# A graph layer on one core: two banks for the zones of the passes, zones placed a unit later, steps of 8 gathered tiles or none, 14 dense sets for 12

## The chip, the core and the metric

The kernel runs on one core of a Trainium2 chip. The metric is the device time of the whole program in microseconds (us); the median of three runs is quoted. One more execution was profiled; it is the one the rows below come from.

The core has a matrix engine (TensorE, in rows PE for the matmuls and PEld for the loads of their stationary operand), VectorE (DVE), ScalarE (ACT), GpSimd (POOL) and SyncE (SP), each with its own instruction stream; they meet at semaphores. Matmuls write PSUM, which has 8 banks of 512 float32 columns on 128 partitions.

## The reference

One layer of a graph network on 6,250 nodes of 256 features and 200,000 edges, sorted by destination:

```python
xn = layernorm(x)
neigh_mean = segment_sum(xn[src], dst) / max(degree, 1)
gnn = l2_normalize(relu(concat([xn, neigh_mean]) @ W + b))
q, k, v = split(xn @ Wqkv)                    # 8 heads of 32
mix = layernorm((softmax(q) * s) @ (softmax(k over nodes)^T v) @ Wout) * gamma
x = x + gnn + mix
t = layernorm(x)
x = x + t + sum over the 2 best of 8 experts of weight_e * (gelu(t @ w1[e] + b1[e]) @ w2[e] + b2[e])
```

## The kernel before, in words

**Edges.** With 32 edges a node on average, edge tile t (128 edges) belongs to about 4 nodes. The 1,563 edge tiles are summed in two ways. The first 264 of them (12 *sets* of 22) are *dense*: TensorE builds an adjacency matrix of the set from one-hot matrices that DVE compares (line 1358: per 4 tiles a narrow comparison, `lo_onehot`, and a wide one, `key_onehot`, 2160 columns), ACT evicts it (line 1040), and TensorE multiplies it with all 49 blocks of node rows (lines 758 and 760). The other 1,299 are *gathered*: POOL issues one indirect DMA a tile (line 645) that fetches 128 rows of a table in DRAM into a ring of 24 slots, and TensorE sums them by one-hot matrices of 32 columns, 4 tiles to a group of 8 matmuls (line 705). 16 gathered tiles make a *zone*: its sums collect in a PSUM bank (`zone_bank`, line 506), ACT copies them to SBUF (`copy_zones`, line 1028), TensorE places them (`turn_zones`, lines 719 and 721, into the bank `turned`), and DVE adds them into the sums of the nodes (`add_zones`, lines 1458 and 1459). The bank `turned` has many users; their order is written out in `use_order`, and each user waits for the one before (`turn_read`).

**Stages.** A start builds the table (to about 73 us). Pass `b1` has 49 units, one a block of 128 nodes: transpose `xn` (line 713), keys and values (`keys_values`, line 820, alternately into the banks `proj` and `hidden0`), copied by ACT (line 1066), with 4 gathered tiles and some dense work in each. Pass `b2` has 49 units that sum the context (line 848) from keys and values loaded again by SP, 3 gathered tiles in each. `plan_b` hands out the dense work: pieces `Build` (one group of 2 tiles, both halves), `Mult` (7 blocks) and `Finish` (place a set) go to the units by a budget (`B1_DENSE`, `B2_DENSE`), half before the unit's own work and half after. After the last set SP also loads the experts' weights. A head (17 gathered tiles in three parts) makes the first block ready. The main stage has 49 blocks of 8 steps, one an expert: `up` (line 926) and `down` (line 937) for the block at hand, with the next block's projection (line 864), `mix` (lines 891 and 894), softmax and norms between, and 0 or 4 gathered tiles ahead of a step (`main_steps`, `MAIN_RATE` 2.52 tiles a step). Each engine's stream is written out in this same order.

**Zones in a unit.** In both passes a zone's bank is always `zone_sum[0]`; `zone_sum[1]` holds the sums of the dense set. So the first tile of a zone waits until the copy of the zone before it (line 694). `turn_zones(u.tiles)` stands at the end of the unit that summed the zone's last tile, just ahead of the next unit's transpose.

Of the kernel before, what the change touches and what calls it, by code (L numbers as in the profile page):

```python
# [11 lines left out]
ACT = mybir.ActivationFunctionType  # L12
# [23 lines left out]

SETS = 12
GROUP_TILES, GROUP_SPAN = 2, 11
# [53 lines left out]

B1_TILES, B2_TILES = 4, 3
B1_DENSE, B2_DENSE = 2.1, 2.7
BUILD_COST, HI_COST, FINISH_COST = 0.46, 0.23, 0.6
HEAD0_TILES = (5, 4, 8)
MAIN_RATE = 2.52
EARLY_EXPERTS = 6
# [57 lines left out]
def plan_b():  # L156

    units, pieces, given, spent, tile = [], dense_pieces(), 0.0, 0.0, 0
    for kind, tiles, budget in (("b1", B1_TILES, B1_DENSE), ("b2", B2_TILES, B2_DENSE)):
        for k in range(BLOCKS):  # L160
            given += budget
            now = []
            while pieces and spent < given:
                spent += pieces[0][0]
                now.append(pieces.pop(0)[1])
            half = len(now) // 2
            units.append(Unit(kind, k, range(tile, tile + tiles), now[:half], now[half:]))
            tile += tiles
    assert not pieces
    return units, tile  # L170
# [9 lines left out]
def main_steps():  # L180

    count = [0, 0] + [min(GATHER_TILES - MAIN_TILE, int(MAIN_RATE * k / QUARTER_TILES) * QUARTER_TILES)
                      for k in range(BLOCKS * EXPERTS - LAG + 1)]
    return [(*divmod(k, EXPERTS), range(MAIN_TILE + count[k], MAIN_TILE + count[k + 1]))
            for k in range(BLOCKS * EXPERTS)]
# [5 lines left out]
TILE_CALLS = [u.tiles for u in UNITS] + HEAD0_PARTS + [tiles for _, _, tiles in STEPS]  # L191
GROUP_LASTS = sorted({t[-1] for t in TILE_CALLS if len(t)} | set(range(ZONE_TILES - 1, GATHER_TILES, ZONE_TILES)))
GROUP_OF_TILE = [n for n, (a, b) in enumerate(zip([-1] + GROUP_LASTS, GROUP_LASTS)) for _ in range(b - a)]
# [3 lines left out]
def groups_through(tile):  # L197

    return GROUP_OF_TILE[tile] + 1


# [5 lines left out]
def use_order():  # L207

    order = ["base", "place", "flag"]
    for u in B1_UNITS:  # L210
        order += [("xn", u.block), *dense_uses(u.before), *dense_uses(u.after)]
        order += [("zone", z) for z in zone_ends(u.tiles)]
    order += ["k_col", "k_row"]
    for u in B2_UNITS:
        order += [*dense_uses(u.before), *dense_uses(u.after)] + [("zone", z) for z in zone_ends(u.tiles)]
    order += [("zone", z) for z in zone_ends(HEAD0_PARTS[0])] + [("q", 0), "context"]
# [34 lines left out]
def gps_kernel(nc, x, src, dst, gnn_w, gnn_b, wqkv, wout, gamma, router_wt, w1, b1t, w2, b2, consts, out):  # L251
    with ExitStack() as ctx:
# [19 lines left out]
        expert = [bank("expert0"), bank("expert1")]  # L272
        kv_bank = [proj, hidden[0]]
        set_sum = zone_sum[1]
# [119 lines left out]
        row_number, row_float = set_sb[0:1, 0:GROUP_SPAN], set_sb[0:1, GROUP_SPAN:2 * GROUP_SPAN]  # L394
        PLACE_SLOT = RING - 6
        place_row = ring[0:1, PLACE_SLOT * (2 * D + 1):RING * (2 * D + 1)].bitcast(F32)[:, 0:SETS * SET_ROWS]
# [109 lines left out]
        def zone_bank(z):  # L506


            return zone_sum[0] if z < MAIN_ZONE else zone_sum[(z - MAIN_ZONE + 1) % 2]

# [164 lines left out]
        def _(pe):  # L675
# [10 lines left out]
            def sum_quarters(tiles):  # L686


                for j in tiles:
                    z = j // ZONE_TILES  # L690
                    if j % ZONE_TILES == 0:
                        if z == MAIN_ZONE:
                            pe.wait_ge(set_copied, SETS)
                        wait(pe, zone_copied, z if z < MAIN_ZONE else z - 1)
                        pe.wait_ge(onehot_made, z + 1)
# [120 lines left out]
            def keys_values(b):  # L816
                pe.wait_ge(turn_read, USE["xn", b] + 1)
                wait(pe, kv_copied, b - 1)
                for c in range(KC):
                    mm = pe.matmul(kv_bank[b % 2][:, :], halves(xnt_b[b % 2])[:, c, :], w_kv3[:, c, :],  # L820
                                   start=c == 0, stop=c == KC - 1)
                mm.then_inc(kv_filled, 1)

            for u in B1_UNITS:
                pe.wait_ge(xn_copied, u.block + 1)
                turn(("xn", u.block), xn_b).then_inc(turn_filled, 1)
                dense(u.before)
                sum_tiles(u.tiles)
                keys_values(u.block)
                dense(u.after)  # L830
                turn_zones(u.tiles)

# [19 lines left out]
            for u in B2_UNITS:  # L852
                dense(u.before)
                sum_tiles(u.tiles)
                add_context(u.block)
                dense(u.after)
                turn_zones(u.tiles)

# [133 lines left out]
        def _(act):  # L992
# [62 lines left out]
            for u in B1_UNITS:  # L1055
# [9 lines left out]
                wait(act, k_maxed, b)  # L1065
                act.activation(kv_b[b % 2], kv_bank[b % 2][:, :], ACT.Copy).then_inc(kv_copied, 1)
                copy_zones(u.tiles)
# [66 lines left out]
        def _(dve):  # L1134
# [337 lines left out]
            for u in B1_UNITS:  # L1472
                for _ in onehots(u.tiles):
                    pass
                dense(u.before)
                if u.block:
                    max_keys(u.block - 1)
                dense(u.after)
                add_zones(u.tiles)
            max_keys(BLOCKS - 1)  # L1480
# [25 lines left out]
            for u in B2_UNITS:  # L1506
                for _ in onehots(u.tiles):
                    pass
                if u.block + 2 < BLOCKS:
                    shift_keys(u.block + 2)  # L1510
                dense(u.before)
                dense(u.after)
                add_zones(u.tiles)
            k_links = chain
# [246 lines left out]
```

## Time and profile before

| | |
|---|---|
| median of 3 runs | 1799.64 us (1799.29 to 1801.54) |
| the profiled execution | 1807.17 us |
| its span, first to last instruction | 1805.4 us |
| busy: PE, PEld, DVE, ACT, POOL | 88%, 66%, 65%, 38%, 71% of the span |
| gathers (POOL) | 1299, 976 ns each |
| mean granted TensorE clock | 0.978 of full speed |

POOL's 71% counts only the gathers' own time; what lies between two of them is told in the rows. A matmul's busy time overlaps its neighbours', so a group's sum is read as time in which the engine did that work.

### The profile page before, as it was taken

What the parts mean: (1) busy time and instruction counts of PE and PEld (TensorE: products, weight loads), DVE (VectorE), ACT (ScalarE), POOL (GpSimd) and SP (SyncE); (2) the same over time, 40 slices, a digit from 0 to 9 for tenths busy, and PEclk for the clock granted to TensorE, in tenths of its full rate; (3) what the DMA queues carried; (4) which work ended last, traced back from release to release, by engine and by line L of the source; (5) the groups of instructions that cost most, each with busy time, mean ns of one, the idle gap of its engine ahead of it and who ended that gap; (6) DMA issues with size and microseconds to landing.
All of it is one profiled execution on the core that took longest, in us unless ns stands there. A gap on an engine that the chain in (4) does not pass through costs nothing.

```text
span 1805.4 us, 34463 instructions
## 1 busy us (share of the span) xinstructions
PE 1590.4 (88%) x11374; PEld 1192.3 (66%) x11374; DVE 1169.5 (65%) x4381; ACT 692.2 (38%) x1736; POOL 1275.3 (71%) x1312
## 2 busy tenths in 40 slices
PE   1298888899975999899999999999999999999988
PEld 1155555577753777677767777777777676777767
DVE  8633333245324777677777777777777677777765
ACT  4644444334321334343333334433433343333332
POOL 1377777777777677777777777777777777777750
PEclk9999999999986999999999999999999999999999
DMA  6666666655575344444443444444344443444420
GB/s 220 207 192 197 196 192 193 198 154 161 152 237 156 100 121 124 118 119 123 123 123 117 118 123 124 123 123 121 116 123 122 123 123 114 122 122 124 123 86 9
DMA packets 144716, 251.15 MB, mean 139 GB/s; under 512 B 28046, under 2 KB 96062, under 8 KB 144542
## 3 DMA queue, kind: packets, MB, share of 16 engines
q0 software_dynamic: 62352, 170.35, 32.7%
q1 hardware_dynamic: 82190, 78.59, 13.6%
q8 instruction: 96, 1.57, 0.4%
q14 instruction: 78, 0.64, 0.1%
HBM read 216.74 MB, written 32.09 MB: 138 GB/s over the span
## 4 chain that ended last, share of the span: by engine, by line
PE 58%; DVE 15%; POOL 12%; issue 7%; ACT 4%; DMA 3%; SPq 1%; POOLq 0%; DVEq 0%; ACTq 0%
POOL sb_ring L645 12%; PE ps_hidden L926 12%; PE ps_expert L937 11%; PE ps_zone L758 4%; PE ps_proj L864 4%; PE ps_zone L760 4%; PE ps_zone L705 3%; PE ps_proj L820 3%; PE ps_hidden L820 3%; PE ps_proj L891 2%; PE ps_turned L713 2%; PE ps_proj L894 2%; PE ps_turned L719 2%; DVE sb_small L1172 2%; PE ps_hidden L848 1%
## 5 line engine op out<-in xcount | busy, mean ns | idle before, releaser
L645 POOL DMA_INDIRECT sb_ring<-xn_table,sb_idx x1299 | 1267.8, 976 | 466.8 <-issue 438.8
L926 PE MATMUL ps_hidden<-sb_arena 128*128 128x128 f32 x3136 | 444.5, 285 | 0.0
L926 PEld LDWEIGHTS ps_hidden<-sb_arena 128*128 128x128 f32 x3136 | 390.6, 193 | 59.5 <-issue 48.6
L937 PE MATMUL ps_expert<-sb_arena,sb_stage 128*128 128x256 f32 x1568 | 413.4, 387 | 13.8 <-DVE sb_arena L1628 10.9
L1100 ACT ACTIVATE sb_stage<-ps_hidden,sb_b_col 128x128 f32<-128x128 f32 x784 | 244.7, 364 | 438.0 <-PE ps_hidden L926 437.2
L937 PEld LDWEIGHTS ps_expert<-sb_arena,sb_stage 128*128 128x128 f32 x1568 | 270.4, 192 | 44.9 <-issue 19.5
L1628 DVE SCALAR_TENSOR_TENSOR sb_arena<-ps_expert,sb_small,sb_arena 128x256 f32<-128x256 f32 x392 | 188.8, 482 | 40.8 <-PE ps_expert L937 27.1
L705 PE MATMUL ps_zone<-sb_ring,sb_onehot 128*32 128x256 f16 (+1 forms) x2598 | 142.8, 283 | 21.8 <-ACT sb_zone_sb L1028 12.8
L758 PE MATMUL ps_zone<-sb_arena,sb_adjacency 128*121 128x256 f16 x588 | 135.1, 273 | 3.6 <-ACT sb_adjacency L1040 3.6
L760 PE MATMUL ps_zone<-sb_arena,sb_adjacency 128*121 128x257 f16 x588 | 134.7, 273 | 0.0
L705 PEld LDWEIGHTS ps_zone<-sb_ring,sb_onehot 128*32 128x32 f16 x2598 | 42.7, 95 | 104.9 <-issue 88.3
L864 PE MATMUL ps_proj<-sb_w_aq,sb_arena 128*128 128x512 f32 x196 | 95.7, 612 | 0.0
L1172 DVE SCALAR_TENSOR_TENSOR sb_small<-sb_small 128x1 f32<-128x1 f32 x441 | 84.4, 219 | 10.5
L758 PEld LDWEIGHTS ps_zone<-sb_arena,sb_adjacency 128*121 128x121 f16 x588 | 79.2, 135 | 12.7 <-issue 6.5
L760 PEld LDWEIGHTS ps_zone<-sb_arena,sb_adjacency 128*121 128x121 f16 x588 | 79.1, 135 | 8.0 <-issue 8.0
L1358 DVE TENSOR_TENSOR sb_key_onehot<-sb_iota_key,sb_rel 128x2160 f16<-128x2160 f16 x66 | 84.3, 1277 | 0.0
L1094 ACT ACTIVATE sb_arena<-ps_turned 128x256 f32<-128x256 f32 x49 | 18.8, 383 | 163.4 <-PE ps_turned L713 163.4
L1358 DVE TENSOR_TENSOR sb_lo_onehot<-sb_iota,sb_lo_pairs 128x512 f16<-128x512 f16 x66 | 28.3, 430 | 73.3 <-PE ps_expert L748 55.3
L1040 ACT ACTIVATE sb_adjacency<-ps_expert 128x275 f16<-128x275 f32 (+1 forms) x176 | 67.6, 420 | 14.9 <-PE ps_expert L748 14.2
L748 PE MATMUL ps_expert<-sb_key_onehot,sb_lo_onehot 128*128 128x275 f16 (+1 forms) x352 | 65.4, 289 | 8.6 <-ACT sb_adjacency L1040 6.6
L713 PEld LDWEIGHTS ps_turned<-sb_consts,sb_arena 128*128 128x128 f32 x196 | 25.4, 142 | 69.4 <-issue 47.1
L1458 DVE CAST sb_zone_deg<-ps_turned 128x1 f16<-128x1 f32 x82 | 12.6, 154 | 87.0 <-PE ps_turned L721 86.4
(183 smaller groups left out, 2187.3 us busy)
## 6 DMA issues: line engine op xcount, KB each, us to landing
sb_ring<-xn_table,sb_idx POOLq DMA_INDIRECT x1299
keys_values<-sb_stage SPq DMA_DIRECT2D x49, 256.0 KB, 2.7
sb_stage<-keys_values SPq DMA_DIRECT2D x96, 128.0 KB
sb_sums<-x SPq DMA_DIRECT2D x7, 896.0 KB, 11.1
sb_stage<-x SPq DMA_DIRECT2D x49, 128.0 KB
xn_transposed<-sb_stage SPq DMA_DIRECT2D x49, 128.0 KB
sb_arena<-xn_transposed SPq DMA_DIRECT2D x49, 128.0 KB, 3.1
sb_arena<-x SPq DMA_DIRECT2D x49, 128.0 KB
```

The source lines that it names most:

```text
L645: pool.indirect_dma_start(ring3[:, place, 0:2 * D], None, table, bass.IndirectOffsetOnAxis(tile_idx, 0)).then_inc(signal, 16)
L705: mm = pe.matmul(to, oh, rows, start=n == 0 and part == 0, stop=last, skip_group_check=True)
L758: pe.matmul(set_sum[0:SET_ROWS, 0:D], adj3[:, h, :], rows16[:, h, 0:D], start=h == 0, stop=False, skip_group_check=True)
L760: mm = pe.matmul(set_sum[0:SET_ROWS, 0:D + 1], adj3[:, h, :], rows16[:, h, D:2 * D + 1], start=False, stop=h == BLOCKS - 1, skip_group_che ...
L820: mm = pe.matmul(kv_bank[b % 2][:, :], halves(xnt_b[b % 2])[:, c, :], w_kv3[:, c, :], start=c == 0, stop=c == KC - 1)
L864: mm = pe.matmul(proj[:, :], halves(xnt[b % 2])[:, c, :], w_aq3[:, c, :], start=c == 0, stop=c == KC - 1)
L926: mm = pe.matmul(hidden[e % 2][:, j * P:(j + 1) * P], w1_sb[:, e, c, j * P:(j + 1) * P], halves(tokens_t[b % 2])[:, c, :], start=c == 0, s ...
L937: mm = pe.matmul(expert[e % 2][:, 0:D], halves(act_h[e % len(act_h)])[:, c, :], w2_sb[:, e, c, :], start=c == 0, stop=c == KC - 1, skip_gr ...
L1100: ins = act.activation(halves(act_h[e % len(act_h)])[:, j, :], hidden[e % 2][:, j * P:(j + 1) * P], ACT.Gelu, bias=b1_col[:, e * KC + j:e ...
L1172: ins = dve.scalar_tensor_tensor(out=h[:, n], in0=z[:, n], scalar=v[:, n], in1=z[:, n], op0=ALU.mult, op1=ALU.mult)
L1358: return dve.tensor_tensor(to.rearrange("p t (c two) -> p t c two", two=2), numbers.rearrange("p (c two) -> p c two", two=2).unsqueeze(1). ...
L1628: dve.scalar_tensor_tensor(out=out_sb[b % 2], in0=expert[e % 2][:, 0:D], scalar=combine[b % 2][:, e:e + 1], in1=out_sb[b % 2], op0=ALU.mul ...
```

## The change

- **Sets.** 14 dense sets for 12: 308 dense and 1,255 gathered tiles for 264 and 1,299. Budgets 2.5 and 3.1 for 2.1 and 2.7; tiles per unit 4.4 and 3.4 for 4 and 3, cut to whole groups of 4, so a unit of `b1` has 4 or 8 tiles and one of `b2` has 4 or none. The passes take 380 gathered tiles for 343, the head 16 for 17, the main stage 859 for 939.
- **Two banks.** Zones of the passes use `zone_sum[0]` and `proj` in turn; keys and values get the single bank `hidden0`.
- **A unit later.** `turn_zones` and `add_zones` of a zone move to the next unit, after its first half of dense work and ahead of its tiles.
- **Main steps.** A step gets 8 tiles or none, at 2.32 tiles a step, rounded up. By the plan's lists 108 steps have tiles, for 235 before, and the last is step 370 of 392 for 375.

```diff
-SETS = 12
+SETS = 14
...
-B1_TILES, B2_TILES = 4, 3
-B1_DENSE, B2_DENSE = 2.1, 2.7
+B1_TILES, B2_TILES = 4.4, 3.4
+B1_DENSE, B2_DENSE = 2.5, 3.1
...
-HEAD0_TILES = (5, 4, 8)
-MAIN_RATE = 2.52
+HEAD0_TILES = (4, 4, 8)
+MAIN_RATE, MAIN_CHUNK = 2.32, 8
...
-            units.append(Unit(kind, k, range(tile, tile + tiles), now[:half], now[half:]))
-            tile += tiles
+            due += tiles
+            stop = int(due / QUARTER_TILES) * QUARTER_TILES
+            units.append(Unit(kind, k, range(tile, stop), now[:half], now[half:]))
+            tile = stop
...
-    count = [0, 0] + [min(GATHER_TILES - MAIN_TILE, int(MAIN_RATE * k / QUARTER_TILES) * QUARTER_TILES)
+    count = [0, 0] + [min(GATHER_TILES - MAIN_TILE, math.ceil(MAIN_RATE * k / MAIN_CHUNK) * MAIN_CHUNK)
...
-GROUP_LASTS = sorted({t[-1] for t in TILE_CALLS if len(t)} | set(range(ZONE_TILES - 1, GATHER_TILES, ZONE_TILES)))
+GROUP_LASTS = [*range(QUARTER_TILES - 1, GATHER_TILES - 1, QUARTER_TILES), GATHER_TILES - 1]
...
+def tiles_behind(unit):
+
+    n = UNITS.index(unit)
+    return UNITS[n - 1].tiles if n else range(0)
...
-        kv_bank = [proj, hidden[0]]
+        kv_bank = hidden[0]
+        pass_zone_sum = [zone_sum[0], proj]
...
-        PLACE_SLOT = RING - 6
+        PLACE_SLOT = RING - 8
...
-            return zone_sum[0] if z < MAIN_ZONE else zone_sum[(z - MAIN_ZONE + 1) % 2]
+            behind = (z - MAIN_ZONE + 1) % 2
+            return pass_zone_sum[behind] if z < MAIN_ZONE else zone_sum[behind]
...
-                        wait(pe, zone_copied, z if z < MAIN_ZONE else z - 1)
+                        wait(pe, zone_copied, z - 1)
...
-                wait(pe, kv_copied, b - 1)
+                wait(pe, kv_copied, b)
...
                 dense(u.before)
+                turn_zones(tiles_behind(u))
                 sum_tiles(u.tiles)
                 keys_values(u.block)
                 dense(u.after)
-                turn_zones(u.tiles)
...
                 dense(u.before)
+                turn_zones(tiles_behind(u))
                 sum_tiles(u.tiles)
                 add_context(u.block)
                 dense(u.after)
-                turn_zones(u.tiles)
+            turn_zones(UNITS[-1].tiles)
...
                 dense(u.before)
+                add_zones(tiles_behind(u))
                 if u.block:
                     max_keys(u.block - 1)
                 dense(u.after)
-                add_zones(u.tiles)
```

`add_zones` moves in the same way in `b2`, and `use_order` follows.

## Rows read from the trace of the kernel before

**Rows 1.** Stretches by stage: us, busy us by engine (instructions), clock, DMA share, GB/s

```profile
80.60:347.20 266.60, 239.67 (x1630) 151.49 (x1626) 85.76 (x175) 115.34 (x292) 205.35 (x202) 0.99 0.64 193
347.20:552.40 205.20, 174.26 (x1445) 132.70 (x1444) 83.84 (x176) 66.52 (x195) 155.85 (x150) 0.92 0.61 183
552.40:578.50 26.10, 13.55 (x67) 8.43 (x68) 14.79 (x62) 1.38 (x4) 19.70 (x22) 0.70 0.37 111
578.50:1399.50 821.00, 777.57 (x5583) 600.28 (x5583) 627.13 (x2571) 312.61 (x799) 617.82 (x648) 0.99 0.41 120
1399.50:1753.60 354.10, 332.92 (x2380) 256.45 (x2379) 263.81 (x1092) 133.86 (x341) 262.95 (x276) 0.99 0.41 119
1753.60:1805.40 51.80, 42.50 (x240) 35.54 (x238) 25.89 (x102) 14.95 (x42) 0.00 (x0) 0.91 0.03 8
```

**Rows 2.** Timeline of POOL: start us, us, operation, idle before it

```profile
227.85 1.93 POOL L645 DMA_INDIRECT sb_ring<-xn_table,sb_idx  x1 [0.30 <-issue]
...
535.14 0.94 POOL L645 DMA_INDIRECT sb_ring<-xn_table,sb_idx  x1 [0.30 <-issue]
...
1013.73 0.94 POOL L645 DMA_INDIRECT sb_ring<-xn_table,sb_idx  x1 [0.30 <-issue]
1014.97 0.94 POOL L645 DMA_INDIRECT sb_ring<-xn_table,sb_idx  x1 [0.30 <-issue]
...
1745.29 0.94 POOL L645 DMA_INDIRECT sb_ring<-xn_table,sb_idx  x1 [0.30 <-issue]
```

**Rows 3.** Waits of POOL in the whole span: us in total, times, longest

```profile
POOL sb_ring L645 <- issue: 438.8, 1240, 61.3
POOL sb_ring L645 <- PE ps_zone L705: 28.0, 59, 6.4
```

**Rows 4.** Groups by line, DVE's wide comparison: xcount, busy us, mean ns

```profile
L1358 DVE TENSOR_TENSOR sb_key_onehot<-sb_iota_key,sb_rel 128x2160 f16<-128x2160 f16 x66 | 84.3, 1277 | 0.0
```

**Rows 5.** The chain that ended last: start us, us, what

```profile
99.89 1.91 PE ps_hidden L820 x4
105.56 1.96 PE ps_proj L820 x4
...
175.68 1.93 PE ps_hidden L820 x4
180.62 1.93 PE ps_proj L820 x4
...
197.29 1.99 PE ps_hidden L820 x4
201.53 1.98 PE ps_proj L820 x4
207.18 1.91 PE ps_hidden L820 x4
...
1711.46 3.56 DMA sb_ring<-xn_table,sb_idx
```

**Rows 6.** Waits of PE from 500 to 553 us

```profile
PE ps_zone L705 <- ACT sb_zone_sb L1028: 10.8, 2, 5.4
```

**Rows 7.** Timeline of PE in the head (568 us) and in the main stage

```profile
568.33 0.63 PE L705 MATMUL ps_zone<-sb_ring,sb_onehot 128*32 128x256 f16 x16
...
1022.33 1.16 PE L926 MATMUL ps_hidden<-sb_arena 128*128 128x128 f32 x8
...
1024.28 0.41 PE L705 MATMUL ps_zone<-sb_ring,sb_onehot 128*32 128x256 f16 x8
1024.62 1.16 PE L926 MATMUL ps_hidden<-sb_arena 128*128 128x128 f32 x8
...
1026.48 1.05 PE L926 MATMUL ps_hidden<-sb_arena 128*128 128x128 f32 x8
```

**Rows 8.** Timeline of PE behind a zone placed in a step of expert 7

```profile
757.03 0.41 PE L713 MATMUL ps_turned<-sb_consts,sb_arena 128*128 128x128 f32 x2 [1.92 <-DVEq L248]
...
758.38 1.92 PE L926 MATMUL ps_hidden<-sb_arena 128*128 128x128 f32 x8
```

More of the change, by code:

```diff
@@ L1 @@
+import math
 from collections import namedtuple
@@ L156, in plan_b @@
 def plan_b():
-    units, pieces, given, spent, tile = [], dense_pieces(), 0.0, 0.0, 0
+    units, pieces, given, spent, tile, due = [], dense_pieces(), 0.0, 0.0, 0, 0.0
     for kind, tiles, budget in (("b1", B1_TILES, B1_DENSE), ("b2", B2_TILES, B2_DENSE)):
@@ L191 @@
 TILE_CALLS = [u.tiles for u in UNITS] + HEAD0_PARTS + [tiles for _, _, tiles in STEPS]
-GROUP_LASTS = sorted({t[-1] for t in TILE_CALLS if len(t)} | set(range(ZONE_TILES - 1, GATHER_TILES, ZONE_TILES)))
+assert all(t.start % QUARTER_TILES == 0 for t in TILE_CALLS if len(t))
+GROUP_LASTS = [*range(QUARTER_TILES - 1, GATHER_TILES - 1, QUARTER_TILES), GATHER_TILES - 1]
 GROUP_OF_TILE = [n for n, (a, b) in enumerate(zip([-1] + GROUP_LASTS, GROUP_LASTS)) for _ in range(b - a)]
@@ L210, in use_order @@
     for u in B1_UNITS:
-        order += [("xn", u.block), *dense_uses(u.before), *dense_uses(u.after)]
-        order += [("zone", z) for z in zone_ends(u.tiles)]
+        order += [("xn", u.block), *dense_uses(u.before)]
+        order += [("zone", z) for z in zone_ends(tiles_behind(u))] + dense_uses(u.after)
     order += ["k_col", "k_row"]
     for u in B2_UNITS:
-        order += [*dense_uses(u.before), *dense_uses(u.after)] + [("zone", z) for z in zone_ends(u.tiles)]
+        order += dense_uses(u.before) + [("zone", z) for z in zone_ends(tiles_behind(u))] + dense_uses(u.after)
+    order += [("zone", z) for z in zone_ends(UNITS[-1].tiles)]
     order += [("zone", z) for z in zone_ends(HEAD0_PARTS[0])] + [("q", 0), "context"]
@@ L817, in keys_values @@
                 pe.wait_ge(turn_read, USE["xn", b] + 1)
-                wait(pe, kv_copied, b - 1)
+                wait(pe, kv_copied, b)
                 for c in range(KC):
-                    mm = pe.matmul(kv_bank[b % 2][:, :], halves(xnt_b[b % 2])[:, c, :], w_kv3[:, c, :],
+                    mm = pe.matmul(kv_bank[:, :], halves(xnt_b[b % 2])[:, c, :], w_kv3[:, c, :],
                                    start=c == 0, stop=c == KC - 1)
@@ L1065, in _ @@
                 wait(act, k_maxed, b)
-                act.activation(kv_b[b % 2], kv_bank[b % 2][:, :], ACT.Copy).then_inc(kv_copied, 1)
+                act.activation(kv_b[b % 2], kv_bank[:, :], ACT.Copy).then_inc(kv_copied, 1)
                 copy_zones(u.tiles)
@@ L1511, in _ @@
                 dense(u.before)
+                add_zones(tiles_behind(u))
                 dense(u.after)
-                add_zones(u.tiles)
+            add_zones(UNITS[-1].tiles)
             k_links = chain
```

## The prediction

> **What bounds the kernel now.** I first cut the span into its stages [rows 1]: pass `b1` (80.6 to 347.2 us), pass `b2` (to 552.4), the head (to 578.5), the main stage. TensorE is busy for 90% of `b1`, 85% of `b2` and 95% of the main stage. POOL looks less busy, but its timeline says otherwise [rows 2]: in the main stage a gather of 0.94 us begins every 1.25 us, with 0.30 us of its own issue between two. Of POOL's waits, 1240 end in "issue" and only 59, 28.0 us in all, in TensorE giving back a slot; 59 x 0.30 of that is plain issue, so POOL was held for some 10 us [rows 3]. It issues without a rest from 73 us to 1745.29, and the span ends 60 us later, since the plan has no tiles in its last 16 steps. So two engines run side by side at nearly the same pace: POOL, whose tiles are late or early, and TensorE, which goes on when they have come. The change gives POOL 44 gathers less, and 44 x 1.25 = 55 us, but shifts 37 of the gathers from the main stage, where TensorE has most to do, into the passes, which also get two more sets. Each stage must be costed on both engines.
>
> **The passes, by gathers.** The last tile of the passes is now the 343rd, issued at 535.14 [rows 2]. Afterwards it is the 380th: 37 x 1.25 = 46.3 us later. Gathers are slower beside DVE's comparisons: one at 227.85 took 1.93 us [rows 2]; over the passes they take 205.35/202 = 1.017 and 155.85/150 = 1.039 us, in the main stage 617.82/648 = 0.953 [rows 1], an excess of 25.8 us for 66 pairs of comparisons [rows 4], 0.39 each. 14 sets have 77 pairs: +4.3. Of POOL's 10 us of hold-ups I put 4 into the passes and let them go, if TensorE keeps up (a choice between nothing and 10). So the last tile is issued at 535.1 + 46.3 + 4.3 - 4 = 581.7, lands up to 3.56 us later [rows 5] and is summed in 0.41 [rows 7]: 585.7, against a stage that ends at 552.4 now. That is +33; with POOL held as now, +37.
>
> The gathers' price beside DVE has a rule: the Trainium skill, "SBUF — State Buffer", section "Who interferes with whom", has VectorE and GpSimd share a port pair that one holds for the whole instruction while the other is shut out. Taken to the letter, every pair would cost POOL at least the wide comparison. By rows that is 1.28 us [rows 4], 11 x 1.28 = 14 us instead of 4.3; the mean excess of 0.39 says that most of a comparison falls where POOL writes nothing, so I keep 4.3 and hold the other as a rival.
>
> **The passes, by TensorE.** In `b1` the starts of the keys and values tell the length of a unit [rows 5]. With one `Mult` 4.24 us (197.29 to 201.53), with two 5.65: a `Mult` costs 1.41 and a bare unit 2.83. With four `Build`s 4.94 (175.68 to 180.62): 0.53 each. With one `Mult` and the end of a zone 5.67 (99.89 to 105.56): a zone costs 1.43, which is its own matmuls and the waits on both sides of them, for ACT's copy and for DVE to empty `turned`. A `Finish` places a set in the same way without the first wait; I take 0.8, between nothing and 1.43. By the plan's lists `b1` gains 7 `Mult`s, 14 `Build`s, 2 `Finish`es and 4 groups of tiles (0.22 each, below): 9.9 + 7.4 + 1.6 + 0.9 = 19.8 us. Its zones go from 12 to 13. Placed a unit later, behind other work, they lose the two waits; between 0.7 (my estimate: half) and 1.43 each that is -8.1 to +1.4. So `b1` takes 11.7 to 21.2 us more. The 36 units of `b2` with dense work gain 7 `Mult`s, 6 `Build`s, a `Finish`, 4 groups and a zone: 15.5 us. The last 12 have none, wait for keys and values behind the experts' weights, and twice for ACT's copy of the one zone bank, 10.8 us in all [rows 6]; the second bank takes that away, and from nothing to all of it comes back. In sum the passes would end at 552.4 + 11.7 to 21.2 + 15.5 - 0 to 10.8 = 569 to 589.
>
> The later of the two engines ends the passes. I take 588, between the gathers' 585.7 with some friction and TensorE's 589: **+35.5 us**, bounds +33 and +41 (two tight paces add their waits).
>
> The single bank for keys and values makes a unit wait for ACT's copy of the last. From the end of the matmuls to the next ones a short unit leaves 4.24 - 1.98 = 2.26 us [rows 5]; the copy of 512 columns has to fit. I cost it at nothing, hidden by the dense work, the transpose and the tiles between. The head keeps its length: its 26.1 us are 13.55 of TensorE [rows 1] and otherwise DVE's chain. The start only gains a few columns and two matmuls ahead of the table's store.
>
> **The main stage.** In steps of experts alone, one without tiles takes 1.86 us (1024.62 to 1026.48), one with four 2.29 (1022.33 to 1024.62) [rows 7]: a visit to the gathered tiles costs 0.43. Two groups in one visit take 0.63 instead of 0.41 [rows 7], so the second adds 0.22. Where a visit stands ahead of a wait for ACT (steps of experts 0 and 2) I count it as hidden; by the plan's lists that leaves 180 visits before and 79 after: 180 x 0.43 - 79 x 0.65 = **-26 us**; if a second group is as dear as the first, -9.5, and with all 235 and 108 exposed -31.
>
> The stage has 55 zones for 60, and 6 for 9 of them end in a step of expert 7, ahead of the next block's transpose. There TensorE waits 1.92 us more for DVE, and the `up` behind it ran at 1.92 us instead of 1.16 [rows 7, 8]: the granted clock had fallen to its lower level, 1.2 of 2.4 GHz, after that idle time. 3 x (1.92 + 0.76) + 5 x 0.7, less something for zones moved to other tight steps: **-10**, bounds -5 and -13.
>
> From 1399.5 on 14 blocks took 354.1 us, 25.3 each; the 33 before took 24.9 [rows 1]. The chain there runs through landings [rows 5]: POOL's 20.2 tiles a block need 25.2 us. With 18.6 they need 23.2, less than TensorE. I take **-3** of the 5.8 us that the difference makes.
>
> Main stage: -39, bounds -22 and -45. **Sum: +35.5 - 39 = -3.5 us** on the profiled execution's 1807.17 us, so 1803.7. That execution is 7.5 us above the median of the runs shown; taken off the median, 1799.64 - 3.5 = **1796**.
>
> **Rivals.**
> - *A second group as dear as the first*: the steps lose 9.5 us instead of 26, 1796 + 16.5 = 1812. Four more landings to wait for speak for it, the 0.63 us of 16 matmuls against. 0.13.
> - *The single keys-and-values bank stalls* (the other side): ACT's copy comes later than 2.26 us after the matmuls, because the copy also waits for DVE's maximum, which now stands behind `add_zones`. In the 25 or so units with a `Build`, 0.8 us each make 20 us: 1816. Against: TensorE places the zone ahead of the same unit's keys. 0.10.
> - *DVE shuts POOL out for whole comparisons* in the passes: 14 us for 4.3, and the gathers end the passes: 1806. 0.08.
> - *More stalls go than I count*: clock and placement in the main stage give 12 us more: 1784. 0.10.
> - *The gathers saved come off the end whole*, POOL being the one bound: 1799.6 - 55 = 1745. TensorE's 95% speaks against. 0.03.
>
> **How the numbers follow.** The forecast, 1788 to 1804, has 0.56: 0.34 faster, 0.20 same, 0.02 slower, where 0.2% (3.6 us) is about what can be told from no change. With the rivals: faster 0.34 + 0.10 + 0.03 = 0.47; slower 0.02 + 0.10 + 0.12 + 0.04 = 0.28, the rest same, 0.25. Range 1781 to 1812: it leaves out 1745 and 1816, and the outer edges of the others.
>
> **What would show it.** Right: POOL still at 1.25 us, and held more often in the main stage; the first projection 33 to 41 us later than 553; units of `b1` with a zone's placement under 1 us dearer; visits of 16 matmuls in 0.63 us; main blocks near 24 us; no landing in the chain after the passes. Wrong: keys and values waiting for ACT's copy; a gap inside a visit; passes that end past 596; or a first projection that is less than 30 us late.

## The result, and the profile after

The change makes the kernel slower: 1825.06 us median (1822.66 to 1834.73) against 1800.59 (1799.29 to 1804.03) for the kernel before beside it, a ratio of 1.0141 with a 95% interval of 1.0119 to 1.0164. The profiled execution took 1826.02 us, its span is 1824.1; that of before was 1807.17 and 1805.4. The two spans differ by 18.7 us, less than the medians by some 6, because the profiled execution of before lay 6.6 us above its median and that of after 1.0; what follows explains the 18.7. The forecast's 1796 missed the median by 29 us. Of these, 22.3 lie between the two profiled executions (1803.7 forecast, 1826.02); the other 6.5 come from taking 7.5 us off to get from the execution to the median, where 1.0 was right.

The stretches of the kernel after, cut at the same places as [rows 1] (end of `b1`, end of `b2`, start of the main stage, last projection); columns: us, busy us by engine (instructions), granted clock, DMA share, GB/s.

```profile
80.60:369.00 288.40, 260.87 (x1834) 170.09 (x1830) 99.91 (x197) 124.35 (x323) 223.20 (x215) 0.99 0.62 185
369.00:587.80 218.80, 184.03 (x1619) 145.09 (x1618) 90.86 (x192) 70.63 (x209) 168.88 (x164) 0.92 0.60 181
587.80:616.00 28.20, 13.84 (x73) 8.13 (x66) 14.48 (x60) 1.08 (x3) 21.43 (x23) 0.62 0.35 103
616.00:1778.00 1162.00, 1076.85 (x7812) 867.67 (x7812) 886.38 (x3644) 444.41 (x1135) 810.37 (x850) 0.99 0.39 113
1778.00:1824.10 46.10, 38.74 (x236) 32.18 (x234) 25.57 (x100) 14.88 (x42) 0.00 (x0) 1.00 0.03 9
```

Against [rows 1] the passes take 507.2 us for 471.8 (+35.4), the head 28.2 for 26.1 (+2.1), the main stage 1162.0 for 821.0 + 354.1 = 1175.1 (-13.1), the end 46.1 for 51.8 (-5.7). Together +18.7. The passes lost what was forecast, to the microsecond. The main stage with its end gave back 18.8 us where 39 were forecast: the error sits there.

TensorE's busy time in the main stage fell by 33.6 us (777.57 + 332.92 to 1076.85), the stage by 13.1. So TensorE now waits. Waits in the main stage; columns: us in total, times, longest. First TensorE's wait for VectorE's `add_expert` in before, then in after the two longest waits of TensorE, and those of POOL:

```profile
PE ps_expert L937 <- DVE sb_arena L1628: 9.9, 22, 0.9
```

```profile
PE ps_expert L951 <- DVE sb_arena L1643: 27.1, 46, 1.3
PE ps_turned L919 <- ACT sb_arena L1108: 15.6, 33, 0.5
```

```profile
POOL sb_ring L658 <- issue: 246.0, 797, 1.7
POOL sb_ring L658 <- PE ps_zone L718: 60.7, 53, 4.8
```

TensorE waits for VectorE's `add_expert` 46 times for 22, 27.1 us for 9.9; POOL is held for some 45 us (60.7 less 53 x 0.30), against 10 in the whole of [rows 3], and no wait of TensorE for a gather is left. The bound was to be TensorE, and it is the engine that the prediction did not cost in the main stage: VectorE.

### The profile page after: what moved, and what is told of

Read it like the earlier page. It is cut to its first block, busy times and chain, and to the rows that moved or that the text cites. A ratio compares the mean times of both kernels' runs of the same rounds, so it can differ in the third digit from the quotient of the medians.

```text
span 1824.1 us, 34946 instructions
## 1 busy us (share of the span) xinstructions
PE 1586.1 (87%) x11607; PEld 1232.0 (68%) x11607; DVE 1186.3 (65%) x4397; ACT 703.8 (39%) x1779; POOL 1238.2 (68%) x1268
## 4 chain that ended last, share of the span: by engine, by line
PE 55%; DVE 25%; POOL 7%; issue 7%; ACT 4%; DMA 2%; DVEq 0%; SPq 0%; POOLq 0%
PE ps_expert L951 12%; PE ps_hidden L940 10%; POOL sb_ring L658 7%; PE ps_proj L878 5%; DVE sb_small L1186 3%; PE ps_hidden L833 3%; PE ps_zone L771 3%; PE ps_zone L773 3%; PE ps_zone L718 3%; PE ps_proj L905 3%; DVE sb_arena L1643 3%; PE ps_proj L908 2%; DVE sb_small L1190 2%; PE ps_turned L726 2%; PE ps_turned L930 2%
## 5 line engine op out<-in xcount | busy, mean ns | idle before, releaser
L658 POOL DMA_INDIRECT sb_ring<-xn_table,sb_idx x1255 | 1230.2, 980 | 490.7 <-issue 425.8
L940 PEld LDWEIGHTS ps_hidden<-sb_arena 128*128 128x128 f32 x3136 | 395.9, 193 | 44.7 <-issue 30.8
L1643 DVE SCALAR_TENSOR_TENSOR sb_arena<-ps_expert,sb_small,sb_arena 128x256 f32<-128x256 f32 x392 | 188.9, 482 | 39.9 <-PE ps_expert L951 25.7
L771 PE MATMUL ps_zone<-sb_arena,sb_adjacency 128*121 128x256 f16 x686 | 157.9, 274 | 2.2 <-ACT sb_adjacency L1054 2.1
L773 PE MATMUL ps_zone<-sb_arena,sb_adjacency 128*121 128x257 f16 x686 | 157.5, 274 | 0.0
L1372 DVE TENSOR_TENSOR sb_lo_onehot<-sb_iota,sb_lo_pairs 128x512 f16<-128x512 f16 x77 | 32.9, 427 | 106.9 <-PE ps_expert L761 71.1
L771 PEld LDWEIGHTS ps_zone<-sb_arena,sb_adjacency 128*121 128x121 f16 x686 | 92.8, 135 | 12.0 <-issue 6.9
L833 PE MATMUL ps_hidden<-sb_w_kv,sb_stage 128*128 128x512 f32 x196 | 99.7, 632 | 0.9
L773 PEld LDWEIGHTS ps_zone<-sb_arena,sb_adjacency 128*121 128x121 f16 x686 | 92.7, 135 | 8.6 <-issue 8.6
L1372 DVE TENSOR_TENSOR sb_key_onehot<-sb_iota_key,sb_rel 128x2160 f16<-128x2160 f16 x77 | 98.5, 1279 | 0.0
L718 PE MATMUL ps_zone<-sb_ring,sb_onehot 128*32 128x256 f16 (+1 forms) x2126 | 89.5, 279 | 8.5 <-DMA sb_ring<-xn_table,sb_idx 8.5
L1186 DVE SCALAR_TENSOR_TENSOR sb_small<-sb_small 128x1 f32<-128x1 f32 x441 | 84.8, 220 | 10.5
L761 PE MATMUL ps_expert<-sb_key_onehot,sb_lo_onehot 128*128 128x275 f16 (+1 forms) x410 | 74.5, 285 | 13.3 <-ACT sb_adjacency L1054 9.1
L1108 ACT ACTIVATE sb_arena<-ps_turned 128x256 f32<-128x256 f32 x49 | 18.8, 384 | 167.3 <-PE ps_turned L726 167.3
L1054 ACT ACTIVATE sb_adjacency<-ps_expert 128x275 f16<-128x275 f32 x205 | 77.6, 421 | 12.9 <-PE ps_expert L761 12.7
L1080 ACT ACTIVATE sb_stage<-ps_hidden 128x512 f32<-128x512 f32 x49 | 29.3, 597 | 125.7 <-PE ps_hidden L833 125.7
```

The costliest lines, as they stand in the source:

```text
L658: pool.indirect_dma_start(ring3[:, place, 0:2 * D], None, table, bass.IndirectOffsetOnAxis(tile_idx, 0)).then_inc(signal, 16)
L718: mm = pe.matmul(to, oh, rows, start=n == 0 and part == 0, stop=last, skip_group_check=True)
L771: pe.matmul(set_sum[0:SET_ROWS, 0:D], adj3[:, h, :], rows16[:, h, 0:D], start=h == 0, stop=False, skip_group_check=True)
L773: mm = pe.matmul(set_sum[0:SET_ROWS, 0:D + 1], adj3[:, h, :], rows16[:, h, D:2 * D + 1], start=False, stop=h == BLOCKS - 1, skip_group_che ...
L833: mm = pe.matmul(kv_bank[:, :], halves(xnt_b[b % 2])[:, c, :], w_kv3[:, c, :], start=c == 0, stop=c == KC - 1)
L940: mm = pe.matmul(hidden[e % 2][:, j * P:(j + 1) * P], w1_sb[:, e, c, j * P:(j + 1) * P], halves(tokens_t[b % 2])[:, c, :], start=c == 0, s ...
```

## Where a block of the main stage spends its time

The chain of work that ended last through one block of after, with visits at experts 5 and 1 and a zone's end at 5; columns: start us, us, what.

```profile
1464.79 0.86 PE ps_proj L908 x4
...
1467.52 0.64 PE ps_turned L930 x2
...
1468.18 0.44 DVE sb_arena L1650
...
1468.64 0.30 DVE sb_arena L1572
...
1472.26 0.49 DVE sb_arena L1643
1472.74 0.40 DVE sb_arena L1585
...
1475.21 0.34 DVE sb_onehot L1372
...
1477.53 0.49 DVE sb_arena L1643
1478.02 0.14 issue
1478.16 1.10 PE ps_expert L951 x4
1479.26 1.72 PE ps_proj L878 x4
1480.97 0.23 PE ps_turned L726 x2
1481.23 0.39 ACT sb_arena L1108
```

The mix is done at 1465.65. From 1468.18 to 1478.02 the chain does not leave VectorE: bias (L1650), norms, join and tokens, with the `add_expert`s (L1643) and a zone's one-hots (L1372) between them in its order. TensorE has run ahead meanwhile, up to the `up` of expert 7, and stands still at the `down` of expert 5 (1478.16) until VectorE has added expert 3, whose PSUM bank this `down` writes. Only then come projection, tokens, experts 0 and 1, and the next mix.

The same block in three kernels, from the start of one mix to the next: before (visits at 4, 5, 7, 1, 2), after (5, 1), and after with a shorter VectorE chain (below). Columns as in [rows 1].

```profile
1537.54:1561.20 23.66, 23.05 (x169) 17.71 (x168) 18.57 (x78) 9.50 (x24) 18.18 (x19) 1.00 0.42 123
```

```profile
1464.63:1488.39 23.76, 22.34 (x162) 18.04 (x161) 18.96 (x78) 9.51 (x24) 17.88 (x20) 1.00 0.41 121
```

```profile
1435.88:1458.94 23.06, 22.11 (x162) 17.97 (x161) 18.02 (x71) 9.49 (x24) 17.57 (x19) 1.00 0.43 124
```

TensorE has 0.71 us less to do in the block after, and the block is no shorter. With 0.94 us of VectorE's work gone it is 0.70 shorter. In the block of before the chain runs on POOL's gathers, and no `down` waits for VectorE: there TensorE, VectorE and POOL all need nearly the same time.

All blocks can be sorted like that. The table holds mean lengths from mix to mix, over the 4th to the 47th block, by the experts in whose steps zones end; it is worked out from the starts of the mix's matmuls (L894 in before, L908 in after) in each trace and from the plan's lists.

```
us (blocks)                            at 3 to 6    at 0 to 2    both         at 7        sum of 44
before                                 23.87 (16)   25.42 (9)    24.71 (11)   27.07 (8)   1099.3
after                                  23.81 (19)   24.84 (13)   24.55 (7)    26.96 (5)   1082.1
after, 2 Newton steps                  23.03 (19)   23.79 (13)   23.62 (7)    27.22 (5)   1048.2
after, 4 tiles a step                  23.77 (19)   25.06 (13)   24.45 (7)    27.48 (5)   1085.9
after, 4 tiles, 2 Newton steps         23.38 (19)   24.20 (13)   23.39 (7)    28.34 (5)   1064.3
before, half the gathers, 2 steps      23.50 (16)   24.36 (9)    23.83 (11)   27.36 (8)   1076.4
```

With three Newton steps the first column is 23.8 us whatever TensorE has to do (and 23.73 in before with half its gathers left out). With two it follows TensorE's work: 23.50 with the visits of before, 23.38 with 4 tiles a step, 23.03 with 8. So 23.8 is the floor that VectorE sets.

The 44 blocks became 17.2 us shorter, the main stage only 13.1: the two blocks ahead of them take 26.46 and 27.35 us in after for 24.61 and 25.20 in before. The cause of that is open.

## The experiments

Theory 1 throughout: VectorE's serial work from the mix to the tokens, as long as TensorE's work beside it, keeps the visits' gain from showing. Theory 2, the rival: TensorE alone sets the main stage and the visits were priced wrongly. Ratios are to the kernel before, run beside each kernel, with 95% intervals.

**A shorter VectorE chain.** One of three Newton steps in the reciprocal root is left out, and a scale that depends on their number follows; the norms are a little less exact.

```diff
-                for three in (3.0, 3.0 * 2 ** 2, 3.0 * 16 ** 2):
+                for three in (3.0, 3.0 * 2 ** 2):
...
```

> The kernel after, with two steps in place of three in the reciprocal root of the find_norms chain on VectorE (the norms are then less exact): some 1.06 us of small VectorE operations are gone from each of the 48 blocks, between the mix and the tokens. Theory 1 (in the kernel after, VectorE's chain from the mix to the tokens ends a block as often as TensorE does, so TensorE's time that the fewer visits saved is waited away on VectorE): the main stage gives back what it fell short of the forecast, 20 us (15 to 25), nearly all of it after the first projection. Theory 2 (TensorE alone sets the main stage, and the price of a visit was mis-sized): within 5 us of the kernel after.

> The kernel before, with the same edit (the norms are less exact here too): again some 1.06 us of VectorE gone from each of 48 blocks. Theory 1: TensorE's visits in the late experts set most blocks, so VectorE's chain is mostly hidden: 5 us faster (0 to 10), much less than the same edit brings in the kernel after. If VectorE's chain bounds both kernels alike, both gain some 20 us. Theory 2: no change in either.

After with two steps: 1787.17 us, 0.9922 (0.9896 to 0.9949), 38 us below after, where the expectation had 15 to 25. TensorE's wait for `add_expert` fell from 27.1 us to 2.6, and the chain of the block above stays on TensorE from the mix to the tokens. From the start of a mix to the end of the tokens (L1598) a block takes 13.56 us with three steps and 12.46 with two, the whole of what was taken out; from there to the next mix 11.03 and 11.36 (means of the 44 blocks). Theory 2 is out. Before with two steps: 1801.92 us, 1.0001 (0.9983 to 1.0019). That does not mean that VectorE leaves before alone: in the main stage of that run TensorE waits for gathers instead.

```profile
PE ps_zone L705 <- DMA sb_ring<-xn_table,sb_idx: 22.6, 27, 2.6
```

**POOL taken away.** In the main stage only every second gather is issued; odd tiles are summed from old contents of their slots, and TensorE waits for the issued gathers only.

```diff
+                if j >= MAIN_TILE and j % 2:
+                    continue
                 z, t = tile_at(j)
...
```

> The kernel before, with only every second gather issued in the main stage (the odd tiles are summed from what their ring slot last held, so the sums are not the reference's); all other work, the visits and their waits on the issued gathers stay. POOL then has half its work there. If TensorE or VectorE sets the pace of the main stage of before: 0 to 10 us faster (the late landings of its second half). If POOL sets it (907 gathers at 1.257 us are 1140 of the 1149 us of 46 blocks): 15 us faster or more, down to what TensorE and VectorE need.

> The kernel before with every second gather of the main stage left out and two Newton steps in place of three. The earlier run with two steps alone gained nothing, and its TensorE waited 22.6 us for gathers. Theory 1 with POOL as the second bound of before: now the shorter VectorE chain shows, 15 to 35 us faster than the kernel before. If VectorE bounds only the kernel after (before is bound by TensorE's visits): within 5 us of the run with half the gathers and three steps.

Three steps: 1796.93 us, 0.997 (0.9959 to 0.9982). Two steps: 1774.5 us, 0.9845 (0.9822 to 0.9868). So POOL does not set the main stage of before (from the third projection to the last it took 1148.2 us for 1149.1; the 6 us lie outside that stretch), VectorE's chain shows in before too, and POOL stands close behind: as soon as the chain is shorter, the gathers are the bound.

**The visits by themselves.** Main steps of 4 for 8 in after, with three and two Newton steps, and of 8 for 4 in before.

```diff
-MAIN_RATE, MAIN_CHUNK = 2.32, 8
+MAIN_RATE, MAIN_CHUNK = 2.32, 4
```

> The kernel after, with main steps of 4 tiles in place of 8 (rate and all else kept): some 158 visits of one group in place of 79 of two. By the prices of the prediction (0.43 us for a visit of one group, 0.65 for one of two) TensorE has 158 x 0.43 - 79 x 0.65 = 16.6 us more. Theory 1: only the visits in experts whose block TensorE ends show, so 5 to 10 us slower. Theory 2 with the forecast's prices: 17 us slower. If a second group is as dear as a visit: no change.

> The kernel after with two Newton steps (norms less exact) and main steps of 4 tiles: the price of visits where VectorE's chain is 1.06 us shorter a block. With three steps the change from 8 to 4 tiles cost 5 us. Theory 1 (a floor of some 23.8 us a block, set by VectorE, hides TensorE's visits): against the run with two steps and 8 tiles now 12 to 17 us slower, near the 16.6 us of the prediction's prices. Theory 2 (visits are worth little in themselves): 5 us slower again.

> The kernel before with one part of the change alone: main steps of 8 tiles or none, same rate, sets, passes and zones' banks. The prediction's term for visits would be some 25 us for it. Theory 1: VectorE's floor lets little of it through, and POOL's gathers (907 at 1.257 us, 1140 of 1149 us) stand just behind: 0 to 9 us faster. If the visits' term holds and POOL gives way: 20 us faster.

After with 4 tiles: 1830.31 us, 1.015 (1.0106 to 1.0194), 5 us slower. With two steps: 1797.58 us, 0.9953 (0.9935 to 0.997), 6 us by the ratios and 10 by the medians slower than with 8 tiles, below the 12 to 17 expected. In the blocks of the table it is 1085.9 - 1082.1 = 3.8 us with three steps and 1064.3 - 1048.2 = 16.1 with two, where the prices gave 16.6. The 16.1 says too much: the profiled execution with 4 tiles (1805.77 us) is the slowest of ten, 8 us above their median, and 5.6 of the 16.1 stand in the five blocks "at 7", where the granted clock was 0.88 in four and 0.94 in one, and with 8 tiles the other way round. The other 39 blocks make 10.5, as the medians do, for 1.2 with three steps. So of the 16.6 us a third or less shows with three steps and some 10 with two: the floor hides part of the visits' price; that the price shows in full without the floor is not shown. Before with 8: 1808.57 us, 1.0008 (0.9997 to 1.0019), nothing gained.

**Where the zones end.** In after, two visits a block at experts 1 and 5, four in every sixth block; shown for the zones at 1. Without the visit at step 3 all visits shift by one, and the zones end at 5. The third kernel is that one with (1, 3, 4, 5) for (0, 1, 2, 5).

```diff
-    count = [0, 0] + [min(GATHER_TILES - MAIN_TILE, math.ceil(MAIN_RATE * k / MAIN_CHUNK) * MAIN_CHUNK)
-                      for k in range(BLOCKS * EXPERTS - LAG + 1)]
+    visits = [3, 5] + [b * EXPERTS + e for b in range(1, BLOCKS - 1)
+                        for e in ((0, 1, 2, 5) if b % 6 == 3 else (1, 5))]
+    count = [min(GATHER_TILES - MAIN_TILE, MAIN_CHUNK * sum(v < k for v in visits))
+             for k in range(BLOCKS * EXPERTS + 1)]
```

> The kernel after with the same tiles in the same visits of 8, but the visits sit in the steps of experts 1 and 5 of every block (four visits in every sixth block), with the zone's end and the next zone's one-hots in the visit of expert 1. A zone costs VectorE some 1.1 us (one-hots 0.42, the two adds 0.57, the placement), and now it lies ahead of the mix, not between the mix and the tokens. Theory 1 (VectorE's work from the mix to the tokens ends a block): some 34 of the 55 zones leave that stretch, 34 x 1.1 x 0.75 (the share of the Newton step that showed) = 28 us faster than the kernel after (15 to 35). Theory 2 (TensorE alone, mis-sized visits): within 5 us of the kernel after.

> The same visits at experts 1 and 5, shifted by one visit, so that the zone's end and the one-hots come in the visit of expert 5, between the mix and the tokens. TensorE's matmuls per block are those of the run with the zones at expert 1. Theory 1: all zones lie in VectorE's stretch, 30 to 60 us slower than with the zones at expert 1, and 10 to 25 slower than the kernel after. Theory 2: the same time as with the zones at expert 1.

> The kernel after with visits at experts 1 and 5, the zone's end at expert 5, and in every sixth block visits at 1, 3, 4 and 5, so that its two zones end at 3 and 5, behind the mix. In the run with visits at 0, 1, 2 and 5 those 8 blocks took 25.48 us beside 23.88 for the others. Theory 1 (what TensorE does behind the mix is hidden in VectorE's floor, what it does ahead of the mix is not): some 24.3 in those blocks, 8 to 11 us faster than that run, 1793 to 1797, faster than the kernel before. If the place of a visit does not matter: the same time as that run.

Zones at 1: 1819.42 us, 1.0098 (1.0075 to 1.0122). Zones at 5: 1803.55, 1.0004 (0.9992 to 1.0016). Zones at 3 and 5: 1804.11, 0.9993 (0.9978 to 1.0008). Against after, zones at 1 gave 6 us where 28 were expected; zones at 5 were 16 us faster than zones at 1, where 30 to 60 slower was expected; and the third kernel took the time of the second, as its rival said. The sign between 1 and 5 is the other way round, so both theories missed, and the first had to be put more exactly. At expert 5 VectorE's `add_zones` stands behind the tokens in its order, off the chain, as its timeline in the block of after above shows (L1598 the tokens, L1472 the zone):

```profile
1477.20 0.41 DVE L1598 TENSOR_SCALAR sb_arena<-sb_arena,sb_small 128x256 f32<-128x256 f32 x1
1477.53 0.48 DVE L1643 SCALAR_TENSOR_TENSOR sb_arena<-ps_expert,sb_small,sb_arena 128x256 f32<-128x256 f32 x1
1477.93 0.15 DVE L1472 CAST sb_zone_deg<-ps_turned 128x1 f16<-128x1 f32 x1
```

TensorE's placing matmuls run there while it is ahead of VectorE. At expert 1 nothing hides them: they stand between the tokens and the next mix. The lengths of the two stretches show it (means of the blocks with two visits in each run): from the start of a mix to the end of the tokens 13.13 us with the zones at 1 and 13.11 at 5, from there to the next mix 11.50 and 10.77. The VectorE work that I charged to a zone does not show in the first stretch; the place of TensorE's matmuls does in the second. TensorE's waits do not differ: what comes behind ACT's copy of the turned softmax (L1106) waits for it in both runs, first with the zones at 1, where that is the placing (L734), then with the zones at 5, where it is mostly the mix (L907):

```profile
PE ps_turned L734 <- ACT sb_stage L1106: 20.5, 36, 0.6
```

```profile
PE ps_proj L907 <- ACT sb_stage L1106: 17.6, 37, 0.5
PE ps_turned L734 <- ACT sb_stage L1106: 5.1, 9, 0.6
```

So what lengthens a block is VectorE's run from mix to tokens, and besides it TensorE's work from the tokens to the next mix. The third kernel shows both halves: with four visits at 0, 1, 2 and 5 the two stretches take 13.31 and 12.16 us, at 1, 3, 4 and 5 they take 14.46 and 10.77. A second zone at expert 3 lies inside VectorE's run, and those blocks took 25.22 us for 23.88; I had counted them as hidden.

**What cost the passes 35 us.** Two runs split it: after with all of the old plan, so that the second bank and the later placing are left (core of a longer diff), and after with the old tiles of the passes only.

```diff
-SETS = 14
+SETS = 12
...
-B1_TILES, B2_TILES = 4.4, 3.4
+B1_TILES, B2_TILES = 4, 3
...
-MAIN_RATE, MAIN_CHUNK = 2.32, 8
+MAIN_RATE, MAIN_CHUNK = 2.52, 4
```

> The kernel after, with the sets (12), the tiles of a unit (4 and 3), the head, the rate (2.52) and the main steps (4) of the kernel before: what is left of the change is the two banks of the passes' zones in turn, the single bank of keys and values, and the zones placed a unit later. The prediction's rows put a few us of TensorE's waits for zone copies in the passes: 0 to 8 us faster than the kernel before if they go, 10 slower if the single bank of keys and values stalls TensorE at each of 48 units.

```diff
-B1_TILES, B2_TILES = 4.4, 3.4
+B1_TILES, B2_TILES = 4, 3
...
-MAIN_RATE, MAIN_CHUNK = 2.32, 8
+MAIN_RATE, MAIN_CHUNK = 2.42, 8
```

> The kernel after with one part undone: 4 and 3 tiles a unit in the passes as before (340 tiles there, not 380), rate 2.42 in the main stage so that the 40 tiles fit in; 14 sets, two banks and steps of 8 stay. Theory 1 (the passes of after end with the gathers, and VectorE's floor keeps the main stage from paying anything back for the tiles that left it): the passes end 20 to 33 us earlier, where TensorE's dense work sets them, the main stage gains 3 us for 2.5 zones more, so 17 to 30 us faster than the kernel after, near the kernel before. If the tiles in the passes did pay in the main stage: their 5 visits of 0.65 and the zones come back, and some more, 10 us or less of gain.

Banks alone: 1794.83 us, 0.9963 (0.9946 to 0.998), with the first projection at 541.03 us for 553.46 (starts of its first weight load). Old tiles: 1820.68 us, 1.0089 (1.0071 to 1.0108), first projection at 575.2 for 588.9 in after. So the banks, with the later placing, gave 12.4 us, two sets with their dense work cost 34.2, the 40 tiles 13.7, and the main stage with 40 tiles more was 10 us longer. My expectation of 20 to 33 us for the tiles missed, and with it that of the whole kernel (4 us faster than after for 17 to 30): without them POOL is held, TensorE's dense work ends the passes. POOL's waits in the passes, after first, then after with the old tiles:

```profile
POOL sb_ring L658 <- PE ps_zone L718: 2.4, 8, 0.3
POOL sb_ring L658 <- PE ps_proj L718: 1.8, 6, 0.3
```

```profile
POOL sb_ring L658 <- PE ps_proj L718: 22.6, 10, 13.6
POOL sb_ring L658 <- PE ps_zone L718: 11.3, 12, 3.1
```

**Both causes undone.** Zones at 5 (3 and 5 in the blocks with four visits) and fewer tiles in the passes. The core of the edit with 4.2 and 3.2; with 4 and 3, every fourth block has four visits.

```diff
-B1_TILES, B2_TILES = 4.4, 3.4
+B1_TILES, B2_TILES = 4.2, 3.2
...
+                        for e in ((1, 3, 4, 5) if b % 5 == 2 else (1, 5))]
```

> The kernel after, all of it computed, with 4.2 and 3.2 tiles a unit in the passes (360 tiles) and the visits of the main stage at experts 1 and 5, in every fifth block at 1, 3, 4 and 5. Theory 1: the passes 20 us shorter than after's (16 to 25), the main stage 20 us shorter (uniform blocks of 23.9, no zone at expert 7 or ahead of the mix), POOL's 879 gathers at 1.257 us (1105) just inside it: 1778 to 1790, faster than the kernel before by 0.7% or more.

> The same with 4 and 3 tiles a unit (340 tiles) and four visits in every fourth block. The passes 20 to 33 us shorter than after's, but POOL now has 896 gathers in the main stage, 1126 us at 1.257, more than the 1112 to 1115 that VectorE's floor gives. Theory 1 with POOL as the next bound: 1778 to 1795, TensorE waiting for landings in the second half. If POOL is no bound: 1770 to 1780.

> The last one with two Newton steps (norms less exact), VectorE's floor 1.06 us a block lower. POOL's gathers from 73 us on, 1255 at 1.257 and some 10 us of rests, end near 1660 to 1670, the last is used and the stage runs out 90 us later: 1750 to 1765 if POOL then sets the pace throughout; 1740 if VectorE's floor was the only bound.

> The same with two Newton steps (norms less exact). Theory 1: VectorE's floor falls by 1.06 us a block until TensorE's own 23.0 us sets it: 30 to 45 us faster than with three steps, 1750 to 1767, the fastest here.

With 4.2 and 3.2: **1783.32 us, 0.9885 (0.9867 to 0.9904)**, faster than both kernels with the whole computation in place and inside its expectation, in part by luck: the passes became 14 us shorter for 20 expected, the main stage 27 for 20. With 4 and 3: 1823.25, 1.0101 (1.0082 to 1.012), with two Newton steps 1820.36, 1.0093 (1.0077 to 1.011). They miss their expectations by 28 and 55 us. In the first TensorE waits for landings,

```profile
PE ps_zone L720 <- DMA sb_ring<-xn_table,sb_idx: 27.3, 10, 4.2
```

and in the second the eleven blocks with four visits take 30.83 us beside 23.06 for the others: POOL is the next bound. Its mean pace is enough to tell so: four blocks ask for 80 tiles, 100.6 us at 1.257, and take 100.4 us with three Newton steps and 100.0 with two; the blocks that ask for 32 tiles, more than the ring's 24, are where TensorE waits. What my expectation of 1660 to 1670 us for POOL's last gather left out is POOL's time in the passes: in the run with two steps it was issued at 1717.2, since the gathers beside comparisons cost some 31 us more than 1.257 each and POOL was held for 24 us there and 10 in the main stage. Zones at 3 and 5 with the tiles of after and two Newton steps: 1769.78, 0.979 (0.9765 to 0.9814), the fastest here, 3 us above its expectation. By the same count it stands at POOL's pace too, as does the run with 4.2 and 3.2: six blocks with 112 tiles take 140.9 us (140.8 at 1.257), five with 96 tiles 120.6 (120.7).

## Why the prediction was wrong

**The passes: right, by the gathers.** +35.5 us forecast, 553.5 to 588.9 measured. The last tile of the passes was forecast to be issued at 581.7; POOL's timeline of after has the 380th here:

```profile
582.86 0.95 POOL L658 DMA_INDIRECT sb_ring<-xn_table,sb_idx  x1 [0.30 <-issue]
```

POOL was no longer held (the 14 waits above are 0.3 each, plain issue), and TensorE waited for landings 11 times in the passes, up to the last tiles:

```profile
PE ps_proj L718 <- DMA sb_ring<-xn_table,sb_idx: 18.5, 8, 4.9
PE ps_zone L718 <- DMA sb_ring<-xn_table,sb_idx: 8.5, 3, 5.9
```

So the gathers ended the passes: the last came 1.2 us later than forecast, landed in 4.54 for 3.56 and was summed in 0.62 for 0.41. The other bound that the forecast leaned on, TensorE's 589, took nothing off for the banks, and was not reached: without the 40 tiles the passes end at 575.2. The price of a gather beside a comparison holds: 223.20/215 and 168.88/164 us a gather against 810.37/850 in the main stage make 30.8 us over 77 pairs, 0.40 each for the forecast 0.39, so on average VectorE does not keep POOL out for a whole comparison; a single gather can lose most of one (1.93 us in [rows 2]). The section "Who interferes with whom" of the Trainium skill's "SBUF — State Buffer" calls the port pair that VectorE and GpSimd share an exclusive lock. That this would cost POOL 1.28 us a pair was my reading of it, held as a rival; the trace does not agree with that reading. TensorE's term for the sets is confirmed in its sum: without tiles they were to cost 9.9 + 7.4 + 1.6 us in `b1` and some 13.9 of the 15.5 in `b2`, 33 in all, and the two runs above give 575.2 - 541.0 = 34.2. Three counts in it were off and nearly cancel: by the plan `b1` gains 17 `Build`s and one `Finish`, not 14 and 2, and `b2` 5 `Build`s, not 6. The banks alone gave 12.4, within the terms for them (4 us of POOL's hold-ups; on TensorE up to 8.1 in `b1` and 10.8 in `b2`). The single bank for keys and values stalled nothing.

**The head:** forecast to keep its length, +2.1 measured.

**The main stage, -39 us: here it failed.** The step is "-26 us" for the visits. The price of a visit is not what failed: a visit of 16 matmuls still takes 0.63 us in after,

```profile
1471.79 0.63 PE L718 MATMUL ps_zone<-sb_ring,sb_onehot 128*32 128x256 f16 x16
...
1478.16 1.10 PE L951 MATMUL ps_expert<-sb_arena,sb_stage 128*128 128x256 f32 x4 [0.47 <-DVE sb_arena L1643]
```

and with VectorE's floor lowered 4 against 8 tiles made some 10 us by the medians of the 16.6 that the prices give, twice what they made with the floor. What was wrong is the step from TensorE to the block: it took a visit that TensorE is spared for a visit that the block is spared. I subtracted work from an engine that is busy for 95% of the stage [rows 1] without adding up the engine beside it. Put into the table: with the block lengths of before and the zones of after the 44 blocks would take 1092.4 us, so the zones' new places are worth -6.9 (forecast: -10 over 48 blocks), and all that the blocks themselves became shorter is 1082.1 - 1092.4 = -10.3 (the two blocks ahead of them lost 4.0). For visits and landings -29 were forecast over 48 blocks, -26.6 over 44. With two Newton steps in both, and half of POOL's gathers taken away in before, the same count gives 1048.2 - 1066.8 = -18.6. So some 8 of the 16 us that are missing there are the floor's. The other 8 were too much even for TensorE alone: up to 3 for landings, and some 5 because fewer than 180 visits were exposed in before, where VectorE's run covered a part of them too; that last split is argued from the table, not tried by itself. The end, which had no term of its own, gave 5.7 us: luck, and without it the miss is larger.

**"-3" for late landings:** no landing is left in the main stage of after; how many of its microseconds that gave can't be told from the floor.

**The rivals.** None described what happened. *A second group as dear as the first* would have taken as much from the visits' term, by another mechanism, and is refuted by the 0.63 us. *The gathers saved come off the end whole* is refuted by POOL's hold-ups. That the chain of after holds more of VectorE than that of before (25% of the span for 15%) is what a row for it would have warned of: in [rows 8] TensorE already waits 1.92 us for VectorE behind the tokens, and I read that as a price of zones at expert 7 alone.

## What to carry to other kernels

Before a saving on the busiest engine is counted, add up each other engine's work, in its own order, between the two points where the engines meet in a loop (here from the mix to the tokens): the block is at least as long as the longest of these sums, and an engine busy for 76% of a stage can hold it. Where three engines run within a few per cent of each other, undoing one bound shows only as much as the next allows, so test a suspected bound by making that engine's work shorter, with the next one taken away. Where work stands in the loop can be worth more than how much of it there is: the same visits with the zones' ends at expert 5 for 1 gave 16 us.

## What was not expected of the hardware

VectorE's smallest operations are far from free. A Newton instruction on one element a partition takes 220 or 158 ns, where `add_expert` takes 482 for 256 elements; and after has 882 such instructions. Groups of after, xcount | busy us, mean ns | idle before:

```profile
L1186 DVE SCALAR_TENSOR_TENSOR sb_small<-sb_small 128x1 f32<-128x1 f32 x441 | 84.8, 220 | 10.5
L1190 DVE SCALAR_TENSOR_TENSOR sb_small<-sb_small 128x1 f32<-128x1 f32 x441 | 57.6, 158 | 10.0
...
L1643 DVE SCALAR_TENSOR_TENSOR sb_arena<-ps_expert,sb_small,sb_arena 128x256 f32<-128x256 f32 x392 | 188.9, 482 | 39.9 <-PE ps_expert L951 25.7
```

One step of three, six such instructions a block, was worth 38 us of 1825, since they stand in the run that sets a block's length.
